# ScalarE's roundings two slots later in its order, and the odd tiles' input turned earlier, in a DeepFM-type kernel with a compressed interaction network

**Profile.** The page is one execution under the profiler, slowest core; times in us unless marked ns, Lnnn a source line. Parts: engine busy times, 40 slices in busy tenths (PEclk is TensorE's granted clock), DMA queues, the critical chain, the costliest instruction groups (busy, mean ns, idle before and its releaser), DMA issues.

```text
span 463.9 us, 6631 instructions
## 1 busy us (share of the span) xinstructions
PE 437.8 (94%) x2367; PEld 377.5 (81%) x2367; DVE 385.4 (83%) x441; ACT 231.8 (50%) x344; POOL 246.0 (53%) x213
## 2 busy tenths in 40 slices
PE   1998989889999999899999998999999999999996
PEld 1996867678888878788888887888888878888985
DVE  5458889999887998988998999799879998788772
ACT  1156566556453555447544464547435555445440
POOL 5777878878778877787818782587400000000000
PEclk9999999999999999999999999999999999999998
DMA  8992643354656666666656555655555555434400
GB/s 302 375 318 30 174 119 97 95 158 96 165 132 174 175 174 174 162 166 163 167 164 159 159 147 161 163 155 160 167 169 168 158 168 168 140 117 131 118 1 2
DMA packets 46924, 71.77 MB, mean 155 GB/s; under 512 B 9287, under 2 KB 17835, under 8 KB 46890
## 3 DMA queue, kind: packets, MB, share of 16 engines
q1 hardware_dynamic: 40234, 69.51, 47.9%
q0 software_dynamic: 6656, 1.82, 5.7%
HBM read 66.34 MB, written 4.96 MB: 154 GB/s over the span
## 4 chain that ended last, share of the span: by engine, by line
PE 72%; DVE 11%; ACT 6%; issue 5%; DMA 4%; SPq 2%; DVEq 0%; ACTq 0%
PE psA L480 7%; PE psA L470 7%; PE psB L481 7%; PE psA L471 7%; PE psB L475 7%; PE psB L472 7%; PE psO L506 6%; PE psO L509 6%; PE psO L508 5%; DVE Qb L874 4%; ACT QHb L655 2%; PE psA L413 2%; PE psB L413 2%; DMA R<-XD 2%; DMA w2raw<-in_w2c 2%
## 5 line engine op out<-in xcount | busy, mean ns | idle before, releaser
L391 POOL DMA_INDIRECT E<-in_table,idx x208 | 245.7, 1181 | 85.0 <-issue 62.4
L655 ACT CAST QHb<-Qb 127x1024 fp32r<-127x1024 f32 (+1 forms) x95 | 99.9, 1052 | 181.4 <-DVE Qb L874 180.1
L874 DVE TENSOR_TENSOR Qb<-R,S 127x1024 f32<-127x1024 f32 (+1 forms) x93 | 113.6, 1221 | 18.4 <-PE psB L481 13.6
L884 DVE TENSOR_TENSOR QLb<-Qb,QHb 127x1024 fp32r<-127x1024 f32 (+1 forms) x95 | 116.1, 1231 | 15.1 <-ACT QHb L655 14.7
L470 PE MATMUL psA<-QHb,AH 127*128 127x512 f32 (+1 forms) x192 | 76.6, 399 | 5.4 <-ACT QHb L655 4.2
L480 PE MATMUL psA<-QLb,AH 127*128 127x512 f32 (+1 forms) x192 | 75.5, 393 | 0.8 <-DVE QLb L884 0.7
L471 PE MATMUL psA<-QHb,AL 127*128 127x512 f32 (+1 forms) x192 | 75.2, 391 | 0.0
L481 PE MATMUL psB<-QLb,BH 127*128 127x512 f32 (+1 forms) x192 | 75.0, 391 | 0.0
L475 PE MATMUL psB<-QHb,BL 127*128 127x512 f32 (+1 forms) x192 | 74.9, 390 | 0.0
L472 PE MATMUL psB<-QHb,BH 127*128 127x512 f32 (+1 forms) x192 | 74.9, 390 | 0.0
L470 PEld LDWEIGHTS psA<-QHb,AH 127*128 127x128 f32 (+1 forms) x192 | 36.1, 188 | 14.7 <-ACT QHb L655 4.3
(11 more groups left out here) (164 smaller groups left out, 673.8 us busy)
## 6 DMA issues: line engine op xcount, KB each, us to landing
R<-XD SPq DMA_DIRECT2D x93, 234.0 KB
S<-XD SPq DMA_DIRECT2D x62, 234.0 KB
TRS<-XD SPq DMA_DIRECT2D x78, 80.0 KB
XD<-X SPq DMA_DIRECT2D x62, 78.0 KB
TQ<-XD SPq DMA_DIRECT2D x26, 156.0 KB
E<-in_table,idx POOLq DMA_INDIRECT x208
w1raw<-in_w1c SPq DMA_DIRECT2D x3, 832.0 KB, 11.8
d1raw<-in_W SPq DMA_DIRECT2D x1, 2048.0 KB, 19.8
```

Of the source, the lines that this page charges most:

```text
L391: pool.indirect_dma_start(E[p][:, ND + f, :], None, table, bass.IndirectOffsetOnAxis(ap=idx[:, t, f:f + 1], axis=0), element_offset=f * V ...
L655: copy(grouped(c, g, QHb, QHs)[p, :, :], grouped(c, g, Qb, Qs)[p, :, :]).then_inc(qh_done, 1)
L874: last = tt(Qb[g][p, :, :], R[p, g:g + 1, :].broadcast_to([p.stop, 2, CW]), S[c % 2][p, :, :], ALU.mult)
L884: last = tt(grouped(c, g, QLb, QLs)[p, :, :], grouped(c, g, Qb, Qs)[p, :, :], grouped(c, g, QHb, QHs)[p, :, :].bitcast(fp32), ALU.subtract)
```

**Timings so far.**

- median of 3 runs: 467.44 us (466.23 to 469.04)
- profiled execution: 465.68 us, span 463.9 us
- TensorE (PE) busy: 437.8 us, 94% of the span
- VectorE (DVE) busy: 385.4 us, 83%
- ScalarE (ACT) busy: 231.8 us, 50%
- GpSimd (POOL) busy: 246.0 us, 53%
- chain that ended last: PE 72%, DVE 11%, ACT 6%, issue 5%, DMA 4%

**Task.**

```python
x_embeds = emb_W[fld, discrete_x]                       # 26 gathered fields of 16, B = 1024
h = concat([x_embeds.reshape(B, -1), dense_x], axis=1)
h = relu(bn(h @ W1 + b1)); h = relu(bn(h @ W2 + b2)); h = relu(bn(h @ W3 + b3))   # 1024, 512, 256
dnn_logits = h @ Wout + bout
x0 = concat([x_embeds, dense_x[:, :, None] * dense_proj], axis=1)                 # 39 fields
xj = x0
for W in (cin_W0, cin_W1, cin_W2):
    xj = einsum('bcd,bnd,fcn->bfd', xj, x0, W)
    p_list.append(xj.sum(axis=-1))
return linear_logits + dnn_logits + concat(p_list, axis=1) @ cin_out_W + cin_out_b
```

**Modification.** For chunks n below 8, ScalarE's four roundings for chunk n + 1 stay at slots 0, 1, 2 and 4 of its order; from chunk 8 on they stand at slots 2, 3, 5 and 6, before the other jobs of that slot. The turned input of tile 3 moves from slot 6 of chunk 9 to slot 4, and that of tiles 5 and 7 from slot 6 to slot 1 of chunks 17 and 25; this moves the transposes on TensorE, the high part on ScalarE (line 646) and the low part on VectorE (lines 918 and 920) together.

```diff
     for t in range(NT):
-        early = {0: (1, 0), 1: (3, 4)}
-        jobs[early.get(t) or ((4 * t - 1, 3) if t % 2 == 0 else (4 * t - 3, 6))].append(("dn", t))
+        early = {0: (1, 0), 1: (3, 4), 3: (9, 4)}
+        jobs[early.get(t) or ((4 * t - 1, 3) if t % 2 == 0 else (4 * t - 3, 1))].append(("dn", t))
...
             for n in range(NC):
                 for k in range(KT):
-                    if n + 1 < NC and n != JOIN and k in (0, 1, 2, 4):
-                        round_high(n + 1, n + 1, {0: 0, 1: "s", 2: 1, 4: 2}[k])
+                    turns = {0: 0, 1: "s", 2: 1, 4: 2} if n < 2 * NG else {2: 0, 3: "s", 5: 1, 6: 2}
+                    if n + 1 < NC and n != JOIN and k in turns:
+                        round_high(n + 1, n + 1, turns[k])
```

**Predicted.** TensorE was taken to bound the kernel, busy 295.6 of 300 us from 154 to 454 us. Waits of 1.8 + 1.9 = 3.7 us, less about 0.7 for new ones, took 3 us off 467.4: 464.4 us, range 461.8 to 467.6.

**Effect.** The edit saved 1.0% of the run time.

The changed kernel takes 461.73 us, the median of 6 runs (461.17 to 462.67), and the kernel before 465.78 us in the runs timed with it (464.72 to 469.04). The ratio is 0.9898, 95% interval 0.9871 to 0.9925: about 1% faster, which is 4.75 us by the ratio and 4.05 us by the two medians, where 3 us were forecast. The forecast started from 467.44 us, the median of 3 runs; with three more runs the median of the kernel before is 465.78 us, 1.7 us lower. The two profiled executions differ less: 465.68 and 462.67 us, spans of 463.9 and 460.8 us.

The account below looks back on a forecast made before the run.

Parts of the forecast that it names:

- Main cause: From 154 to 454 us TensorE bounds the kernel; almost nothing but its 4.4 us of idle time can be won.
- the start of the sum: The time of the kernel before, taken as 467.4 us, from which 3 us were subtracted.
- a term put at nothing: The granted clock was said to be full throughout, so no gain was counted for it.
- The sum of the waits: TensorE's waits for an activation, 1.8 us, and at pairs 2 and 3, 1.9 us: 3.7, less about 0.7 for new waits.
- some 5 us were forecast: Turned five slots earlier, the input's low part on VectorE is ready some 5 us sooner, which wins 1.9 us.
- Roundings lose little by standing later: ScalarE's roundings wait for VectorE anyway, 140.9 us in 66 times, so standing later costs them little.
- the strongest way to the slower side: Relus waiting ahead of roundings delay subtractions 1 to 2 us; eight of 24 chunks at 0.6 us give 469 us; slower 0.10.

Follow-up runs that it names:

- whole, again: The whole change timed and traced once more with no further edit, against the kernel before: 461.92 us, ratio 0.9893.

**Why the prediction was right in its direction and wrong in its size.**

**Main cause, right.** The prediction said that TensorE bounds the kernel and that almost nothing but its idle time can be won. Before, it was idle for 4.4 us between 154 and 454 us; after, for 1.4 us in one trace and 0.5 us in another of the same kernel. Three waits are gone: 1.8 us near 191 us, where an output waited for a bank that an activation, queued behind three roundings on ScalarE, had yet to free; and 1.2 and 0.7 us at the first outputs of pairs 2 and 3, where the low part of the turned input stood behind VectorE's chunk sum. With just these addressed (roundings later in chunks 10 and 26, tiles 5 and 7 turned early) the kernel took 462.65 us against 466.46 before, 3.8 of the 4.9 us that the whole change without tile 3's move won in the same set. The Trainium skill ("Perfetto Trace Analysis", Optimization Strategy) advises to find the gaps on the engine to be improved and what each waits for; by that advice the trace gave the right three gaps.

**The step that failed: the start of the sum, and with it a term put at nothing.** The sum was "3 us of 467.4", and 467.44 us was the median of only 3 runs, while the trace that gave the 3 us is of a run of 465.68 us. With 6 runs the kernel before takes 465.78 us. Of the 464.4 - 461.7 = 2.7 us between forecast and result, 1.7 us are this start, and 1.0 us is the gain, 4.05 us by the medians instead of 3. (By the ratios, 4.75 and 5.0 us, the gain was missed by more.) The low end of the range, 461.8 us, lies 5.6 us below 467.4, but only 4.0 us below 465.8, and this much was won.

The term put at nothing is the clock. The prediction said that it is full throughout, and this held for the one trace read. But of 46 later runs of the kernel before, 19 have a mean granted clock of 0.993 or less, and in the set of 29 these took 467.1 us where the others took 465.5. None of the 18 runs of the whole change, with or without tile 3's move, has so low a clock. The difference of 465.5 - 461.9 = 3.6 us is also that of two traced spans (463.9 and 460.3 us); the median of all 29 is another 0.9 us higher. The low clock goes with the wait of 1.8 us: with the roundings late in chunk 10 alone that wait is gone, the waits of 1.2 and 0.7 us stay, and none of 12 runs has it. With the inputs turned early alone, where the longest wait is one of 1.67 us for an input, 1 of 12 has it. (If 19 in 46 were still the rate, none in 12 would happen about once in 600 times.) No trace of the kernel before was taken in such a run, so where in it the clock falls stays open. Nor is the clock the whole scatter: 5 of those 12 runs took 465.1 to 466.7 us at 0.994 or more, the other 7 took 463.0 to 464.0.

**The sum of the waits itself was nearly right.** The waits of 1.8 + 1.9 = 3.7 us went, and 0.7 us was taken off for new ones. The waits for a low product, 0.67 us before, came to 1.4 us in one trace and 0.4 us in the other: 0.8 us off in the first, which leaves 2.9 us, and 0.3 us to be added in the second, which is near its 3.9 us. That the second came out higher was not foreseen. The low part of pair 2's input came 8.7 us sooner (ready at 273.56 instead of 282.31), where some 5 us were forecast.

**Roundings lose little by standing later: true only together with the turned inputs.** The prediction gave 1.8 us to the roundings and 1.9 us to the turned inputs, and added. With the roundings late in chunk 10 alone the kernel was 0.44% faster, with the inputs turned early alone 0.52%, together 4.5 us of the 4.75 and 5.0 us of the whole, each of the two known to about 1.1 us either way: so far the sum holds. But with the roundings late from chunk 8 on and the inputs as before it took 467.24 us against 466.37, ratio 1.0018, no gain at all. By chunk 11 TensorE was 2.5 us further than at chunk 7; it gave back 1.6 us at pair 2 and 3.1 us at pair 3, where it waited 2.68 and 2.59 us for the low part of the input instead of 1.24 and 0.66, and ran at a lower clock for some 3 us after the second.

At pair 3 this is what the prediction named as the strongest way to the slower side: a rounding now stood behind an activation that waited 2.50 us for its matmuls, the subtraction waited 2.27 us for the rounding, and VectorE was about 2 us late from chunk 23 to 25. At pair 2 VectorE was late after waits of 1.05 us for nothing that the profile shows and 0.23 us for a load; why they come there stays open. The whole change has the same late VectorE at chunk 23 (its sum of the chunk starts 5.2 us after TensorE's last products of it instead of 3.1), but there the low part was ready at 374.54, 5.1 us before TensorE wanted it at 379.61. What still reached TensorE there is one wait of 0.4 us for a low product, where 0.6 us in each of some eight of 24 chunks were feared (in fact the roundings stand later in 23). So the turned inputs do not only win their own waits; they hide what the later roundings cost. That the roundings late everywhere are still worth having with them (1.1 us in the medians over late in two chunks) is likely, not certain.

**Tile 3's move: worth nothing.** It was not priced. Left out, the kernel takes 461.59 us (ratio 0.9891), the same as with it. Without the later roundings it even makes TensorE wait 1.67 us for an input that ScalarE has not yet spread.

How far TensorE had come in each kernel shows all of this at a glance. Start of the first of TensorE's last products of a chunk (line 487), in us sooner (-) or later (+) than in the kernel before, each worked out from the two traces:

| chunk | whole change | whole, again | roundings alone | turns alone | chunk 10 alone |
|---|---|---|---|---|---|
| 7 | +0.5 | +0.7 | -0.2 | -0.1 | -0.6 |
| 10 | +0.9 | +0.2 | -0.6 | +1.6 | -0.8 |
| 11 | -1.1 | -1.9 | -2.7 | -0.4 | -2.9 |
| 16 | -1.1 | -1.9 | -2.7 | -0.4 | -2.5 |
| 18 | -2.5 | -3.3 | -1.0 | -1.8 | -2.5 |
| 24 | -2.6 | -3.3 | -1.0 | -1.8 | -2.5 |
| 26 | -2.9 | -3.6 | +2.1 | -1.8 | -2.5 |
| 31 | -2.9 | -3.6 | +2.1 | -1.8 | -2.5 |

The row of chunk 7 is scatter that was there before the change can act. The gain of the whole change is two steps, at chunks 10 to 11 (2.1 us) and 16 to 18 (1.4 us), and a small one of 0.3 us at 24 to 26; with the roundings alone the second and third step go the other way.

**What to carry to other kernels.**

On an engine that is 98% busy the gain is near the sum of its few waits, and each can be read from the trace. But an order that is changed everywhere to remove one wait also moves work where nothing was wrong: with the roundings late in one chunk the 1.8 us were won, with them late in 23 chunks they were lost again. Ask at each later wait whether the engine that was last there is made later by the change itself, and test the narrow edit beside the broad one. Put an operation that frees a buffer ahead of one in the same queue that will have to wait anyway; where the wait moved is then seen in what that queue waits for (140.9 us for VectorE became 87.9, and 48.4 for TensorE). Start the sum from many runs and not from three, and look at their granted clock: one trace is one execution, and here it was one of the faster kind.

**What the runs showed of the hardware that was not expected.**

With the roundings alone, a wait of 2.59 us was followed by a lower clock. Windows of that trace (start and end in us, busy time of TensorE, of its weight loads, of VectorE, ScalarE and GpSimd with the number of instructions, then clock, DMA share and GB/s), and then TensorE's outputs after the wait:

```profile
372.00:382.00 10.00, 8.65 (x41) 6.71 (x39) 9.35 (x11) 5.61 (x8) 0.00 (x0) 1.00 0.52 156
382.00:386.00 4.00, 2.76 (x12) 2.79 (x13) 3.42 (x6) 1.09 (x2) 0.00 (x0) 0.58 0.28 100
386.00:404.00 18.00, 18.00 (x107) 15.89 (x107) 14.30 (x15) 9.98 (x14) 0.00 (x0) 1.00 0.55 166
```

```profile
383.24 0.55 PE L506 MATMUL psO<-A0H,W1H 128*128 128x256 f32 x1 [2.59 <-issue]
...
384.23 0.41 PE L508 MATMUL psO<-A0L,W1H 128*128 128x256 f32 x1
384.44 0.41 PE L509 MATMUL psO<-A0H,W1L 128*128 128x256 f32 x1
...
386.47 0.28 PE L508 MATMUL psO<-A0L,W1H 128*128 128x256 f32 x1
386.59 0.28 PE L509 MATMUL psO<-A0H,W1L 128*128 128x256 f32 x1
```

The same matmuls started every 0.21 us (384.44 - 384.23) and, 2 us later, every 0.12 us again: the lower of the two clock levels (1.2 GHz), then the full one. From the first output to the next chunk's matmul (line 470) it took 387.67 - 383.24 = 4.4 us against 385.37 - 382.21 = 3.2 us before, so the low clock cost about another 1.3 us. A wait of 2.68 us at 281 us in the same trace was not followed by this; its clock stayed 1.00. So a wait of this length may or may not cost the clock as well. That trace's mean clock is 0.991. An estimate from its rows: 4 us at 0.58 take 4 x 0.42 / 466 = 0.004 off the mean, which is about the distance between the two groups of runs of the kernel before (0.992 to 0.993 and 0.995 to 0.997). The counts fit it: 9 of the 12 runs of this kernel, with its two waits of 2.6 and 2.7 us, are in the lower group, 19 of 46 of the kernel before, whose longest wait in this stretch is 1.8 us, and none of 12 when only its waits of 1.2 and 0.7 us are left.
